# Attention rounds with score tiles of four heads, and the stages between them placed inside the rounds

## What was changed

The program is written anew as a fast path, with the old program (its rounds as loops) kept behind it as a general path, which runs only if a flag computed late in the fast path says so: a bound on the scores is exceeded, or an update step no longer moves the queries.

In the fast path a score tile holds four heads, 128 keys and 256 queries, made by sixteen matmuls of 32 by 256, and there are two score tiles in every round. The operands are kept and loaded by group of four heads. Each tile is weighed two tiles later by four matmuls of 32 by 256. The masked tile of the hash round is replaced by bucket sums computed with the projections. The drain of sums is done on transposed halves, with a reciprocal of 16 numbers a partition. The two remaining banks of PSUM serve the work of the other stages: a table gives each of their steps a position among the 64 tiles of an image, and all engines walk it. Four chunks of the update projections and two of the gates are placed in the middle mixture.

```diff
+NT = 2 * 4 * KT
+QW = 256
+RINGS = 4
+ROUNDS = ["plain", "hash", *["update"] * UPDATE_STEPS, "plain"]
+FINAL = len(ROUNDS) - 1
+ROUND_SCALE = [SCALE0, SCALE2, *[SCALE3] * (UPDATE_STEPS + 1)]
...
+def group_items(r):
+    items = [(qq, kt) for qq in range(4) for kt in range(KT)]
+    return [*items[:VIRTUAL_AT], None, *items[VIRTUAL_AT:]] if ROUNDS[r] == "hash" else items
...
+P1_STEPS = {0: "xn", 1: "qk", 2: "q", 3: "v", 4: "k", 5: "vout", 6: "norm", 7: "bound", 8: "store"}
+GN_STEPS = {0: "stats", 1: "group", 2: "var", 3: "std", 5: "scale"}
+P2_STEPS = {0: "proj", 1: "add", 2: "mean", 4: "ctr", 5: "var", 7: "std", 9: "xn", 10: "qv", 11: "q", 12: "hash", 13: "codes",
+            14: "val", 15: "onehot", 17: "bucket", 19: "store"}
+SA_STEPS = {0: "sum", 1: "spread"}
+G_STEPS = {0: "add", 1: "mean", 3: "ctr", 4: "var", 6: "std", 8: "xn", 9: "gate", 11: "top", 14: "gexp", 16: "one", 18: "tr", 20: "store"}
+P4_STEPS = {0: "mean", 2: "ctr", 3: "var", 5: "std", 7: "xn", 8: "qk", 10: "sq", 12: "hvar", 14: "hstd", 16: "v", 17: "q", 20: "k", 21: "ktr",
+            23: "kout", 24: "norm", 25: "store"}
...
+FF_STEPS = {0: "proj", 1: "add", 2: "mean", 4: "ctr", 5: "var", 7: "std", 9: "xn", 10: "gate", 11: "logit", 12: "gexp", 13: "top", 16: "tr", 17: "store"}
+FE_STEPS = {**{e: f"mix{e}" for e in range(E)}, E: "bias", E + 1: "out"}
...
+    for r, b in slots((0, 1)):
+        here = place.setdefault((r, b), {})
+        if r == 0:
+            first = []
+            if b == 0:
+                first.append(1)
+            if b + 2 < B:
+                first.append(b + 2)
+            at = 0
+            for n in first:
+                put(here, at, "gn", n, GN_STEPS)
+                for h in range(2):
+                    put(here, at + 6 + 9 * h, "p1", 2 * n + h, P1_STEPS)
+                at += 26
+            if b:
+                for h in range(2):
+                    put(here, 25 + 19 * h, "p2", 2 * (b - 1) + h, P2_STEPS)
+                    if h == 1 and b == B - 1:
+                        put(here, 63, "sa", 0, SA_STEPS)
+        elif b == 0:
+            for h in range(2):
+                put(here, 20 + 19 * h, "p2", 2 * (B - 1) + h, P2_STEPS)
+            put(here, 60, "sa", 1, SA_STEPS)
+        else:
+            for h in range(2):
+                put(here, 20 + 22 * h, "g", 2 * (b - 1) + h, G_STEPS)
+            if b + 1 < B:
+                put(here, 63, "sa", b + 1, SA_STEPS)
+    slot = 4
+    for c in (NCH - 2, NCH - 1):
+        for off, step in enumerate(G_STEPS.values()):
+            moe.setdefault(slot + off, []).append(("g", c, step))
+        order.append(("g", c))
+        slot += len(G_STEPS) + 2
+    for c in range(4):
+        for off, step in enumerate(P4_STEPS.values()):
+            moe.setdefault(slot + off, []).append(("p4", c, step))
+        order.append(("p4", c))
+        slot += len(P4_STEPS) + 1
+    assert slot < NCH * E
+    for r, b in slots(range(2, 6)):
+        here = place.setdefault((r, b), {})
+        at = 0
+        if r == 2 and b + 2 < B:
+            for h in range(2):
+                put(here, 32 * h, "p4", 2 * (b + 2) + h, P4_STEPS)
+                if h == 0 and b:
+                    for k in range(2):
+                        put(here, 27 + 2 * k, "nq", 2 * (b - 1) + k, NQ_STEPS)
+        elif r < FINAL or b == 0:
+            if r > 2 or b:
+                for k in range(2):
+                    put(here, 26 + 2 * k, "nq", ((r - 2) * B + b - 1) * 2 + k, NQ_STEPS)
+        if r == FINAL and b == 0:
+            put(here, 34, "rerun", 0, RERUN_STEPS)
+            put(here, 42, "router", 0, ROUTER_STEPS)
+        if r == FINAL and b:
+            if b > 1:
+                for h in range(2):
+                    c = 2 * (b - 2) + h
+                    if h:
+                        here.setdefault(8, []).append(("fl", c, "load"))
+                    put(here, 20 * h, "fe", c, FE_STEPS)
+            for h in range(2):
+                put(here, 30 + 17 * h, "ff", 2 * (b - 1) + h, FF_STEPS)
+            here.setdefault(50, []).append(("fl", 2 * (b - 1), "load"))
+    for stage, c in (("fe", NCH - 4), ("fl", NCH - 3), ("ff", NCH - 2), ("fe", NCH - 3), ("fl", NCH - 2), ("ff", NCH - 1), ("fe", NCH - 2),
+                     ("fl", NCH - 1), ("fe", NCH - 1)):
+        d = {}
+        if stage == "fl":
+            d[0] = [("fl", c, "load")]
+        else:
+            put(d, 0, stage, c, FF_STEPS if stage == "ff" else FE_STEPS)
+        tail.append(d)
...
+def fast(nc, a, rerun, rerun_set, dma_sem):
...
+        scores = [pb(f"scores{u}", [128, L]) for u in range(2)]
+        acc = [pb(f"acc{u}", [128, HALF]) for u in range(2)]
+        s0, s1 = (pb(f"side{u}", [128, CH]) for u in range(2))
...
+            def load_group(r, b, g):
+                kind = ROUNDS[r]
+                if (r, b) != (0, 0):
+                    if (r, b) == (2, 0):
+                        sp.wait_ge(act_used, (NCH - 1 + g) * E)
+                    else:
+                        rr, bb = (r, b - 1) if b else (r - 1, B - 1)
+                        sp.wait_ge(weighed, key_at(rr, bb, g) + KEYS)
+                if r == 0:
+                    sp.wait_ge(parts_out, stores_until["p1", 2 * b + 1])
+                elif r == 1:
+                    sp.wait_ge(parts_out, stores_until["p2", 2 * b + 1])
+                elif r == 2:
+                    sp.wait_ge(parts_out, stores_until["p4", 2 * b + 1])
+                else:
+                    sp.wait_ge(parts_out, stores_until["nq", ((r - 3) * B + b) * 2 + 1])
+                version = max(0, r - 2)
+                q_at, k_at = (version * B + b) * 3, b * 3
+                k_src = qp_dram if kind == "hash" else kp_dram
+                for slot in range(6):
+                    row0 = (k_at + K_PART[slot]) * C + g * GH * D
+                    sp.dma_start(k_op[g][slot * D:(slot + 1) * D], k_src[row0:row0 + GH * D, :].rearrange("(h d) l -> d h l", d=D)).then_inc(loaded[g], 16)
+                    row0 = (q_at + Q_PART[slot]) * C + g * GH * D
+                    sp.dma_start(q_op[g][slot * D:(slot + 1) * D], qp_dram[row0:row0 + GH * D, :].rearrange("(h d) l -> d h l", d=D)).then_inc(loaded[g], 16)
+                if kind == "hash":
+                    for side, op in ((0, k_op), (1, q_op)):
+                        row0 = (b * 2 + side) * (CODES * H)
+                        sp.dma_start(op[g][CODES_AT:CODES_AT + CODES],
+                                     code_dram[row0:row0 + CODES * H, :].rearrange("(c h) l -> c h l", h=H)[:, g * GH:(g + 1) * GH, :]).then_inc(loaded[g], 16)
+                src = ktok_dram if kind == "update" else val_dram
+                sp.dma_start(v_op[g].rearrange("p k h e -> p (k h e)"), src[(b * GROUPS + g) * 128:(b * GROUPS + g + 1) * 128, :]).then_inc(loaded[g], 16)
...
+            def score(r, b, g, n, item):
+                K = CODES_AT + CODES if ROUNDS[r] == "hash" else CODES_AT
+                into = scores[n % 2]
+                if n >= 2:
+                    pe.wait_ge(probs_ready, n - 1)
+                if item is None:
+                    for lo in range(0, L, HALF):
+                        for j in range(GH):
+                            ins = pe.matmul(into[32 * j:32 * j + BUCKETS, lo:lo + HALF], kvirt[0:K, :], q_op[g][0:K, j, lo:lo + HALF], start=True, stop=True)
+                else:
+                    qq, kt = item
+                    for j in range(GH):
+                        for c in range(0, 128, 32):
+                            ins = pe.matmul(into[c:c + 32, j * QW:(j + 1) * QW], k_op[g][0:K, j, kt * 128 + c:kt * 128 + c + 32],
+                                            q_op[g][0:K, j, qq * QW:(qq + 1) * QW], start=True, stop=True)
+                ins.then_inc(scores_ready, 1)
+            def weigh(r, b, g, n, w, item):
+                if item is None:
+                    return
+                qq, kt = item
+                hf, lo = qq // 2, (qq % 2) * QW
+                last = kt == KT - 1
+                pe.wait_ge(probs_ready, n + 1)
+                if kt == 0 and qq % 2 == 0 and group_of(r, b, g):
+                    pe.wait_ge(acc_used, DRAINS * (group_of(r, b, g) - 1) + hf + 1)
+                for j in range(GH):
+                    ins = pe.matmul(acc[hf][32 * j:32 * j + 2 * D, lo:lo + QW], v_op[g][:, kt, j, :], ring[:, w % RINGS, j * QW:(j + 1) * QW],
+                                    start=(kt == 0), stop=last and ROUNDS[r] != "hash", skip_group_check=True)
+                if last and ROUNDS[r] == "hash":
+                    pe.wait_ge(sa_set, b + 1)
+                    for j in range(GH):
+                        ins = pe.matmul(acc[hf][32 * j:32 * j + 2 * D, lo:lo + QW], vvirt[:, b % 2, g, j, :], vtile[:, qq * QW:(qq + 1) * QW],
+                                        start=False, stop=True, skip_group_check=True)
+                ins.then_inc(weighed, 1)
+            def attend(rounds):
+                late = []
```

(172 more changed lines are left out.)

1612 lines of the change are left out of this document (1281 added, 331 removed).

## What the kernel has to compute

```python
x = conv_attention(x)            # group norm, q/k/v, softmax attention per image, projection, residual
x = x + sin(W @ coords + b)      # fourier term
t = tokens(x)
q = ln(t) @ Wq.T + bq            # hash attention: scores count only where the 5-bit buckets of the
s = where(bucket_i == bucket_j, q q^T * scale, 0)      # two tokens agree, and are 0 elsewhere
t = t + softmax(s) @ v
t = t + sum_e w_e * (silu(a_e) * g_e) @ W2_e           # 8 experts (128 -> 2 x 256 -> 128), top 2
q, k = headnorm(ln(t) @ Wq), headnorm(ln(t) @ Wk)
for _ in range(3):
    new_q = softmax(q k^T / 4) @ k
    q = where(norm(new_q - q) > 1e-4, new_q, q)
t = t + (softmax(q k^T / 4) @ v) @ Wo + bo
t = t + sum_e w_e * (gam_e * (ln(t) @ expert_e + b_e) + beta_e)   # 8 experts, top 2, 128 -> 128
```

## The kernel as it stood

| | |
|---|---|
| median of 3 runs | 5185.54 us (5185.07 to 5189.36) |
| the profiled execution's own time | 5183.52 us |
| its span in the profile | 5181.5 us, 98503 instructions |
| TensorE busy | 4398.8 us (85%), 44239 matmul records |
| ScalarE busy | 3519.7 us (68%) |
| VectorE busy | 2251.3 us (43%) |
| mean granted clock | 0.929 |
| DMA | 417.88 MB, mean 81 GB/s |
| chain that ended last | PE 48%, ACT 31%, DVE 10%, DMA 6% |

### Profiler output for the unedited kernel

How to read it: one execution, slowest core, us unless ns; L and a number is a source line. 1 busy time by engine, 2 the same in 40 slices (tenths; PEclk the granted TensorE clock), 3 DMA queues, 4 the chain that set the end, 5 groups by cost and what they waited for, 6 DMA issues and landing times.

```text
span 5181.5 us, 98503 instructions
## 1 busy us (share of the span) xinstructions
PE 4398.8 (85%) x44239; PEld 1714.0 (33%) x44239; DVE 2251.3 (43%) x2569; ACT 3519.7 (68%) x3862; POOL 226.0 (4%) x452
## 2 busy tenths in 40 slices
PE   5599976599996999998665999999999987999657
PEld 2233322233332444443232333333333322333322
DVE  5333357122223666665442444444444442333354
ACT  3399942488885333333555999999999987999200
POOL 0000000000000000000000000000000000000000
PEclk8799987799998999999887999999999998999768
DMA  3644412642421111111226455555555544443068
GB/s 131 141 77 75 75 40 73 101 75 46 79 43 48 34 49 49 49 46 53 97 101 129 87 87 87 89 101 104 89 89 93 95 90 69 75 77 75 11 122 172
DMA packets 175914, 417.88 MB, mean 81 GB/s; under 512 B 24876, under 2 KB 27070, under 8 KB 164480
## 3 DMA queue, kind: packets, MB, share of 16 engines
q1 hardware_dynamic: 156544, 363.29, 35.8%
q0 software_dynamic: 18944, 48.26, 4.0%
HBM read 286.68 MB, written 95.55 MB: 74 GB/s over the span
## 4 chain that ended last, share of the span: by engine, by line
PE 48%; ACT 31%; DVE 10%; DMA 6%; issue 3%; SPq 2%; POOL 0%; ACTq 0%; DVEq 0%
ACT ring L934 27%; PE ps_b L690 14%; PE ps_a L663 11%; PE ps_a L810 8%; PE ps_b L663 4%; PE ps_b L794 3%; PE ps_b L574 2%; DMA arena<-weight_scratch 2%; DMA arena<-shift_scratch 1%; PE ps_a L574 1%; DVE arena L1084 1%; SPq L523 1%; DMA arena<-gate_scratch 1%; DVE arena L1092 1%; DVE arena L1090 1%
## 5 line engine op out<-in xcount | busy, mean ns | idle before, releaser
L934 ACT ACTIVATE ring<-ps_a 128x1024 f32<-128x1024 f32 (+1 forms) x2350 | 2338.6, 1095 | 234.8 <-PE ps_a L663 214.9
L690 PE MATMUL ps_b<-ring,vals 128*32 128x512 f32 x12288 | 1629.3, 595 | 18.5 <-issue 12.1
L663 PE MATMUL ps_a<-arena 97*32 97x512 bf16 (+1 forms) x17776 | 1353.4, 384 | 175.5 <-DMA arena<-shift_scratch 91.2
L1175 DVE COPY araw<-ps_b 128x1024 f32<-128x1024 f32 x96 | 117.6, 1225 | 2016.8 <-PE ps_b L690 2016.8
L934 ACT ACTIVATE ring<-ps_b 128x1024 f32<-128x1024 f32 x850 | 972.6, 1144 | 18.9 <-PE ps_b L663 18.7
L663 PEld LDWEIGHTS ps_a<-arena 97*32 97x32 bf16 (+1 forms) x17776 | 439.6, 95 | 1262.3 <-ACT ring L934 615.6
L1181 DVE RECIPROCAL zsum<-zsum 128x1024 f32<-128x1024 f32 x96 | 629.1, 6553 | 3.3
L663 PE MATMUL ps_b<-arena 97*32 97x512 bf16 x6800 | 544.5, 383 | 14.3 <-issue 8.0
L690 PEld LDWEIGHTS ps_b<-ring,vals 128*32 128x32 f32 x12288 | 385.8, 110 | 359.6 <-issue 59.2
L1018 ACT ACTIVATE arena<-ps_a,ring 128x512 f32<-128x512 f32 x256 | 175.9, 687 | 470.2 <-PE ps_a L810 469.8
L810 PE MATMUL ps_a<-arena,ring 128*128 128x512 f32 x1024 | 468.5, 601 | 12.2 <-DVE arena L1360 12.2
(11 more groups left out here) (192 smaller groups left out, 2571.1 us busy)
## 6 DMA issues: line engine op xcount, KB each, us to landing
arena<-qp_scratch SPq DMA_DIRECT2D x336, 256.0 KB
arena<-kp_scratch SPq DMA_DIRECT2D x240, 256.0 KB
arena<-gate_scratch SPq DMA_DIRECT2D x128, 256.0 KB, 4.6
arena<-weight_scratch SPq DMA_DIRECT2D x128, 256.0 KB, 8.6
val_scratch<-vals SPq DMA_DIRECT2D x24, 1024.0 KB, 6.5
vals<-val_scratch SPq DMA_DIRECT2D x24, 1024.0 KB, 17.3
vals<-ktok_scratch SPq DMA_DIRECT2D x24, 1024.0 KB, 16.2
att<-anorm POOLq DMA_DIRECT2D x320, 64.0 KB, 2.4
```

The lines of the kernel that those rows point to most:

```text
L663: ins = pe.matmul(into[c:c + 32, lo:lo + HALF], keys[:, c:c + 32], q_op[u][0:K, h, lo:lo + HALF], start=True, stop=True)
L690: ins = pe.matmul(acc[32 * j:32 * j + 2 * D, lo:lo + HALF], v, tile[:, lo:lo + HALF], start=(what == 0), stop=(what == order[-1]), skip_gr ...
L934: act.activation(ring[:, (st % 2) * GH + j, 0:width], scores[(st * GH + j) % len(scores)][:, 0:width], ACT.Exp, scale=scale).then_inc(prob ...
L1175: dve.tensor_copy(araw[:], acc[:]).then_inc(acc_used, 1)
```

## On the chip

Slower: a run takes 3.1% more time than it did.

The changed kernel took 5345.13 us (median of 4 runs, 5334.65 to 5357.13) against 5185.31 us before (4 runs), a ratio of 1.0306 with a 95% interval of 1.0291 to 1.0321. It is slower by 160 us; 4520 us was forecast. The kernels of the experiments further down ran once each.

A forecast was written before the change was run, and what follows sets the result against it. Rounds before were taken as bound by ScalarE and TensorE at once. Tiles 2995, inserted work 475, VectorE waits 80, middle mixture 740, start 100 and tail 130 sum to 4520 us, range 4250 to 4750.

The forecast's parts named there:

- no cost of its own, as the columns are equal: Score and weighing matmuls in the rounds: halving their width doubles their number, priced at no added time.
- tile time: Attention tiles in the rounds, all alternating between two buffers: 0.97 us each, 2995 us in all.
- inserted work: TensorE work of the removed stages, done inside the rounds: about 475 us, plus 80 for VectorE chains that TensorE awaits.
- Middle, start and tail: Outside the rounds: middle mixture 740 us (780 before), start 100, tail of four mixtures of eight products 130.
- feared slow side: New test fires and the general program runs after the fast one: about 9500 us; slower in all had chance 0.04.
- short matmuls add 0.22 us to every tile: Score tiles in the rounds: the added time per tile that would cancel the gain; slower in all had chance 0.04.

## Looking back

### Why the prediction was wrong

**The steps that failed.** The forecast gave the halved matmuls "no cost of its own, as the columns are equal". That put a term of 465 us at nothing. The columns are equal, and so is the tile time between holes, 0.92 us. But a round has 48 matmuls and weight loads for each 1024 columns of scores instead of 24. TensorE receives its instructions by DMA in blocks of 16 KB, 256 instructions, so a block lasts five tiles instead of ten, 4.9 us. When the thirteen loads of a group of four heads are issued at once, the DMA engines are about 90% busy for 17 us, the next block arrives late, and TensorE stands still in the middle of a tile for 3 to 7.5 us, most often over 5; behind that it runs at half clock for some 6 us. This happens in 31 of the 32 groups of the second and third update rounds, which hold almost nothing but attention (the two bare rounds): they took 611 and 587 us in place of the 497 forecast for each. The second step that failed is the size of the inserted work, 555 us with its waits, which came to 1091 (below).

**The main cause, shown.** With the same instructions and the loads of a group spread over 20 tiles, the kernel took 4880.5 us, 465 us less; the two bare rounds took 472 us each, without a hole, at full clock. With the bursts kept and the matmuls for the scores cut to a quarter, so that a block lasts 11.8 us, the blocks were as late as before and the holes vanished too; that kernel took 5230.1 us all the same, as a tile then needs 1.11 us of TensorE. And the kernel before, given only halved matmuls, went from 5184.6 to 5804.7 us. So the late instruction blocks, with the clock that they cost, turn a gain of 305 us over the kernel before into a loss of 160. In the trace of the changed kernel 57 stops, 275 us together, end 1.2 to 1.8 us after a block has landed, and with the loads spread 5 stops, 27 us, are left. The half clock between the first tile and the last fell from 732 to 358 us; an estimate that half of this difference is lost, with the 247 us of stops, gives 434 of the 465.

The Trainium skill, page "Runtime: NRT & Kernel Launch", section "Instruction fetch mechanics", says that instructions come in blocks of 16 KiB, 256 of them, through a DMA queue of the sequencer's own; the trace agrees, with 620 DMAs of 16384 bytes. It also calls the cost of crossing a block mostly hidden; the measured stops of 3 to 7.5 us in a burst differ, and the measurement decides.

Where the block loses its time is shown in part. In the bare rounds its own transfer takes 1.0 to 1.9 us in the holes, as elsewhere, and TensorE goes on 1.2 to 1.8 us after it; but it starts 8.9 to 13.4 us after the block before it, where some 5 us are usual. So it waits before its transfer, while the loads run. The Trainium skill, page "DMA: Bandwidth & Descriptors", section "Queues, rings and completion order", says that each DMA engine takes the queues in turn, a packet at a time. How the engines took their turns, and so what the block waits behind, no run here shows.

**The tile time was close.** The forecast took 0.97 us for tiles that alternate between two buffers. In the bare rounds with spread loads they ran at 0.92, with ScalarE busy for 470 of 471 us: with weighing behind every tile, two buffers are enough. That term was 163 us too large (3088 tiles at 0.917 are 2832 us).

**The inserted work was sized at half of what it cost.** The work of the removed stages, done inside the rounds, was put at 475 us plus 80 for waits. In the kernel with spread loads, where few stops at blocks are left (four of them, 24 us, in the last round), the six rounds take 748, 678, 750, 472, 472 and 795 us. Above 470 for the bare tiles that is 278, 208, 280, 325 us for the four rounds with inserted work, 1091 together. TensorE stands idle for 95, 65, 144 and 95 us of these four rounds, 399 together in place of the 80; of that its direct waits for VectorE's steps are 73 us in the first (for the normalized input, the values, the split keys), 42 in the second, some 110 in the third and 40 in the last. And 358 us between the first tile and the last pass at half clock, most of it in these four rounds and none in the bare ones, which the forecast did not price at all. How the rest of the 1091 divides between the matmuls' own time and the slow clock is not separated. By size this miss, 536 us, is as large as that of the late blocks; it takes most of the gain that the forecast saw, but by itself leaves the kernel 305 us faster than before.

**Middle, start and tail were right.** The mixture of eight experts, the start (in which the first tiles already run) and the tail took 724, 90 and 121 us in that kernel against 740, 100 and 130 forecast, and 25 us for the first load of the first update round were not in the sum. Together: 2995 - 163 for the tiles, 555 + 536 for the inserted work and 724 + 25 + 90 + 121 give 4883 us, close to the 4880.5 measured; the late blocks add the other 465.

**The feared slow side.** The general program, whose start was named as the strongest way to a slower kernel, did not run. The other one named, that short matmuls add 0.22 us to every tile, nearly happened in the bare rounds (1.17 us a tile in place of 0.97), but as stops and slow clock at the edges of blocks and not as slower matmuls.

### What to carry to other kernels

Count TensorE's instructions as well as its columns: with equal columns, halving the width of the rounds' matmuls took the kernel before from 347 instruction blocks to 641, and blocks come late while a burst of loads fills the DMA engines. If TensorE stops in mid-tile with nothing awaited, see whether the stops come about a multiple of 256 instructions apart, in a burst of loads, and end just after an instruction DMA has landed; spreading the loads over the time they have was worth 465 us for one added wait. Work that is moved into saturated rounds should be priced with its waits and the slow clock behind them, not with its matmul time alone.

### What the runs showed of the hardware

- In the changed kernel's two bare rounds (the second and third update rounds, with nothing inserted for TensorE) an instruction block moves in 1.0 to 1.9 us, but may start up to 13.4 us after the one before it while loads fill the DMA engines, where some 5 us are usual. TensorE stopped when a block lasts 4.9 us and did not stop when it lasts 11.8 us.
- Behind the stops of 3 to 7.5 us in these rounds the granted clock is 0.50 (1.2 GHz) for some 6 us, so a tile takes 1.7 us and not 0.92. Between the first tile and the last the changed kernel passes 732 us at half clock, and the one with spread loads 358, of which none lies in the two bare rounds.
- A tile whose scores come from sixteen bf16 matmuls of 32 weight columns with 256 moving columns, each on its own strip of the output, takes 0.92 us (ScalarE's pace), and one with four of 128 weight columns and the same moving data 1.11 us, with the same weighing between them. The score matmuls stream equally fast in both; the difference lies where scores and weighing follow each other (0.10 against 0.20 us to the first weighing, 0.24 against 0.31 us to the next scores). The Trainium skill, page "TensorEngine Tiling (Array Packing)", section "Overview", says that the array can be set up as independent tiles, with a speedup where a dimension is small. The strips gain here too, by the numbers above, though the scores need all 128 columns and the gain is not in the score matmuls' own pace.
- VectorE's transposed drain needs a reciprocal of 16 numbers a partition, 0.25 us twice for each group of four heads, where the old one took 6.55 us for 1024. VectorE fell from 2251 to 1972 us busy in all, and in the bare rounds TensorE never waited for it, with the loads in a burst or spread.
